# Latent attention and retrieval: operations moved between steps, two operands split in two parts

## The edit

In the retrieval the fp32 score product becomes three fp32r products; `x_norm` is split by ScalarE (high) and GpSimd (low), `score_w` once in the setup. In the latent attention the inverse sums are kept as a high and a low part, on partitions 0 to 7 and 32 to 39 of one fp32r tile, and one fp32r product with a doubled 0/1 matrix spreads both. The inverting, turning and copying of the sums, the ternary products, and the transposing of the next rows are issued one step later or so; ScalarE copies chunk 3 of the probabilities ahead of the exp of its step, not behind it; TensorE turns the inverse sums before it turns the probabilities of the step.

```diff
@@ retrieve_experts
-        score_w = sb("b_score_w", [P, C, 2 * H * K])
+        score_hi = sb("b_score_hi", [P, C, 2 * H * K], F32R)
+        score_lo = sb("b_score_lo", [P, C, 2 * H * K], F32R)
...
+            def split_norm_low(j):
+                pool.wait_ge(xnh_ready.sem, xnh_ready.at(j, 1))
+                pool.tensor_tensor(xn_lo[:, :, :], x_norm[:, :, :], xn_hi[:, :, :].bitcast(F32), ALU.subtract) \
+                    .then_inc(xnl_ready.sem, 1)
...
                 if more:
+                    split_norm_low(j + 1)
                     split_low(j + 1)
...
             def scores(j, t):
                 if t == 0:
-                    pe.wait_ge(xn_ready.sem, xn_ready.at(j, 1))
+                    pe.wait_ge(xnl_ready.sem, xnl_ready.at(j, 1))
                 pe.wait_ge(topk_read.sem, topk_read.at(j, t + 1 - 1))
                 for a in range(2):
                     for c in range(C):
-                        last = pe.matmul(sim_b[a][:, :], x_norm[:, c, t * P:(t + 1) * P],
-                                         score_w[:, c, a * H * K:(a + 1) * H * K], start=(c == 0), stop=(c == C - 1))
+                        rows, cols = slice(t * P, (t + 1) * P), slice(a * H * K, (a + 1) * H * K)
+                        last = three_pass(pe, sim_b[a][:, :], xn_hi[:, c, rows], xn_lo[:, c, rows],
+                                          score_hi[:, c, cols], score_lo[:, c, cols], c == 0, c == C - 1)
...
                 last.then_inc(xn_ready.sem, 1)
+                act.wait_ge(xn_ready.sem, xn_ready.at(j, 1))
+                act.activation(xn_hi[:, :, :], x_norm[:, :, :], ACT.Copy).then_inc(xnh_ready.sem, 1)
@@ attend_latents
-        pair_of = sb("c_pair_of", [2 * T, T, 2, DH])
-        inv_rows = sb("c_inv_rows", [2 * T, P])
+        pair_of = sb("c_pair_of", [PART + 2 * T, T, 2, DH], F32R)
+        inv_rows = sb("c_inv_rows", [PART + 2 * T, P], F32R)
...
-        INVERT = {(2, 1): 0, (4, 1): 1, (6, 1): 2}
-        TURN_INV = {(2, 2): 0, (4, 2): 1, (7, 1): 2}
-        COPY_INV = {(2, 3): 0, (4, 3): 1, (7, 2): 2}
+        INVERT = {(2, 2): 0, (4, 2): 1, (6, 2): 2}
+        TURN_INV = {(2, 3): 0, (4, 3): 1, (7, 2): 2}
+        COPY_INV = {(3, 0): 0, (5, 0): 1, (7, 3): 2}
         SPREAD = {(3, 0): 0, (5, 0): 1, (7, 3): 2}
...
+        TERNARY, FINISH = {(1, 3): 0, (2, 0): 1}, {(2, 0): 0, (2, 1): 1}
+        TURN_ROWS = {(6, 3): 0, (7, 0): 1}
...
                         if hh == 0:
                             unit(j, 10 + t)
+                        if (hh, t) in TURN_INV:
+                            turn_inverses(j, TURN_INV[hh, t], prev, more)
                         turn_and_weigh(hh, t)
                         if prev and (hh, t) == (1, 0):
                             ternary_rows(j - 1)
-                        if prev and hh == 1 and t >= 2:
-                            ternary_product(j - 1, t - 2)
-                        if (hh, t) in TURN_INV:
-                            turn_inverses(j, TURN_INV[hh, t], prev, more)
+                        if prev and (hh, t) in TERNARY:
+                            ternary_product(j - 1, TERNARY[hh, t])
...
-                        if more and hh == 6 and t >= 2:
-                            turn_rows(j + 1, t - 2)
+                        if more and (hh, t) in TURN_ROWS:
+                            turn_rows(j + 1, TURN_ROWS[hh, t])
...
@@ attend_latents, ScalarE
                     for t in range(T):
+                        take_chunks(j, hh, t, (3,))
                         weigh_probs(j, hh, t)
...
-                        take_chunks(j, hh, t)
+                        take_chunks(j, hh, t, (1, 2, 4))
...
-                        if more and (hh, t) in ((6, 2), (6, 3)):
-                            take_rows(j + 1, t - 2)
-                        if more and (hh, t) == (7, 0):
+                        if more and (hh, t) in TURN_ROWS:
+                            take_rows(j + 1, TURN_ROWS[hh, t])
+                        if more and (hh, t) == (7, 1):
                             take_rows(j + 1, C)
@@ attend_latents, VectorE
-                dve.tensor_copy(inv_rows[:, :], sum_b[1][0:2 * T, 0:P]).then_inc(inv_rows_kept.sem, 1)
+                dve.tensor_copy(inv_rows[0:2 * T, :], sum_b[1][0:2 * T, 0:P]).then_inc(inv_hi_kept.sem, 1)
+                dve.wait_ge(inv_hi_kept.sem, inv_hi_kept.at(j, c + 1))
+                dve.tensor_tensor(inv_rows[PART:PART + 2 * T, :], sum_b[1][0:2 * T, 0:P], inv_rows[0:2 * T, :].bitcast(F32),
+                                  ALU.subtract).then_inc(inv_rows_kept.sem, 1)
...
-                        if more and (hh, t) == (7, 1):
+                        if more and (hh, t) == (7, 2):
                             split_low(j + 1)
...
+            dve.wait_ge(sel_made.sem, 2)
+            dve.tensor_scalar(inv_rows[:, :], ident[0:PART + 2 * T, :], 0.0, None, ALU.mult).then_inc(sel_made.sem, 1)
+            wide = pair_of[:, :, :, :].rearrange("k t e d -> k (t e d)")
+            for t in range(T):
+                last = dve.tensor_scalar(wide[:, t * P:(t + 1) * P], ident[0:PART + 2 * T, :], 0.0, None, ALU.mult)
+            last.then_inc(sel_made.sem, 1)
+            dve.wait_ge(sel_made.sem, 4)
+            for row in (0, PART):
+                last = dve.tensor_copy(pair_of[row:row + 2 * T, :, :, :], pair_ones[:, :, :, :])
+            last.then_inc(sel_made.sem, 1)
```

More of the change, by code:

```diff
@@ L534, in retrieve_experts @@
         x_norm = sb("b_x_norm", [P, C, R])
+        xn_hi, xn_lo = sb("b_xn_hi", [P, C, R], F32R), sb("b_xn_lo", [P, C, R], F32R)
         x_rows = sb("b_x_rows", [P, T, D])
@@ L557, in retrieve_experts @@
         raw_in, xn_ready = sig("b_raw_in", 16), sig("b_xn", 1, 1)
+        xnh_ready, xnl_ready = sig("b_xnh", 1), sig("b_xnl", 1)
         xh_ready, xl_ready = sig("b_xh", 1), sig("b_xl", 1, 1)
@@ L652, in turn @@
                 assert chain.n == (2 * POOL_TILE if more else 0), chain.n
+            split_norm_low(0)
             split_low(0)
@@ L682, in _ @@
                         pe.wait_ge(s_act.sem, 6 + n - 3)
-                        pe.wait_ge(s_dve.sem, n - 3)
+                        pe.wait_ge(s_dve.sem, 2 * C + n - 3)
                     for k in range(4):
@@ L688, in _ @@
             pe.wait_ge(s_act.sem, 6 + n)
-            pe.wait_ge(s_dve.sem, n)
+            pe.wait_ge(s_dve.sem, 2 * C + n)
             def scores(j, t):
                 if t == 0:
-                    pe.wait_ge(xn_ready.sem, xn_ready.at(j, 1))
+                    pe.wait_ge(xnl_ready.sem, xnl_ready.at(j, 1))
                 pe.wait_ge(topk_read.sem, topk_read.at(j, t + 1 - 1))
@@ L778, in _ @@
                     act.wait_ge(s_tr.sem, 2 + 2 * a + c + 1)
-                    act.activation(score_w[:, c, a * H * K:(a + 1) * H * K], bank[2 + 2 * a + c][:, :], ACT.Copy) \
+                    act.activation(score_hi[:, c, a * H * K:(a + 1) * H * K], bank[2 + 2 * a + c][:, :], ACT.Copy) \
                         .then_inc(s_act.sem, 1)
@@ L844, in _ @@
         def _(dve):
+            for a in range(2):
+                for c in range(C):
+                    dve.wait_ge(s_act.sem, 2 + 2 * a + c + 1)
+                    cols = slice(a * H * K, (a + 1) * H * K)
+                    dve.tensor_tensor(score_lo[:, c, cols], bank[2 + 2 * a + c][:, :], score_hi[:, c, cols].bitcast(F32), ALU.subtract) \
+                        .then_inc(s_dve.sem, 1)
             n = 0
@@ L1013, in attend_latents @@
     SCALE = DH ** -0.5
+    PART = 32
     ident, neghalf = cst["ident"], cst["neghalf"]
@@ L1059, in attend_latents @@
         invs = sb("c_invs", [P, H * T])
-        pair_of = sb("c_pair_of", [2 * T, T, 2, DH])
-        inv_rows = sb("c_inv_rows", [2 * T, P])
+        pair_of = sb("c_pair_of", [PART + 2 * T, T, 2, DH], F32R)
+        inv_rows = sb("c_inv_rows", [PART + 2 * T, P], F32R)
         inv_cols = sb("c_inv_cols", [P, N])
+        pair_ones = inv_cols[0:2 * T, :].rearrange("k (t e d) -> k t e d", t=T, e=2)
         stats = sb("c_stats", [P, T, 6])
@@ L1079, in attend_latents @@
         inv_done, inv_turned, inv_rows_kept = sig("c_inv", CH), sig("c_inv_turned", CH), sig("c_inv_rows_kept", CH)
+        inv_hi_kept = sig("c_inv_hi_kept", CH)
         inv_spread, inv_kept = sig("c_inv_spread", CH, 1), sig("c_inv_kept", CH, 1)
@@ L1201, in _ @@
             chain.link(pool.memset(ones[:, :], 1.0))
-            pool.memset(pair_of[:, :, :, :], 1.0).then_inc(sel_made.sem, 1)
+            pool.memset(pair_ones[:, :, :, :], 1.0).then_inc(sel_made.sem, 1)
             pool.wait_ge(sel_made.sem, 1)
-            pool.affine_select(out=pair_of[:, :, :, :], in_=pair_of[:, :, :, :], compare_op=ALU.is_equal, fill=0.0,
+            pool.affine_select(out=pair_ones[:, :, :, :], in_=pair_ones[:, :, :, :], compare_op=ALU.is_equal, fill=0.0,
                                base=0, pattern=[[-1, T], [-T, 2], [0, DH]], channel_multiplier=1).then_inc(sel_made.sem, 1)
@@ L1489, in _ @@
             pe.wait_ge(s_act.sem, SETUP_ACT)
```

(8 more changed lines are left out.)

## What the kernel has to compute

```python
# retrieval: x is [4096 rows, 256], w_q [2*8*128, 256], keys [8, 64, 2, 128]
q = (xn @ w_q.T).reshape(b, n, 2, h, kd).transpose(2, 0, 1, 3, 4)
sim = jnp.einsum('pbnhd,hkpd->pbnhk', q, keys)
s, i = jax.lax.top_k(sim, k)
...
# latent attention: 8 batches, 512 latent rows, 512 + 64 keys, 8 heads of 64
sim = jnp.einsum('bhqd,bhfd->bhqf', q * scale, k)
alphas = jax.nn.softmax(sim, axis=-1)
out = jnp.einsum('bhqf,bhfd->bhqd', alphas, v)
out = out.transpose(0, 2, 1, 3).reshape(b, Nz, H * Dh)
x = x + out @ Wout
# last layer: a weight of -1, 0, 1 times a scale
x = x + jnp.einsum('bsi,oi->bso', layernorm(x), w_ternary * scale)
```

## Baseline

| what | value |
|---|---|
| median of 3 runs | 2216.79 us (2216.56 to 2216.93) |
| the profiled execution's own time | 2216.49 us |
| its span | 2214.8 us |
| TensorE (PE) busy | 2051.6 us, 93% |
| TensorE weight loads (PEld) busy | 1672.8 us, 76% |
| VectorE (DVE) busy | 1589.0 us, 72% |
| ScalarE (ACT) busy | 819.4 us, 37% |
| GpSimd (POOL) busy | 417.6 us, 19% |

### Profiler output for the unedited kernel

The page is one execution under the profiler, slowest core; times in us unless marked ns, Lnnn a source line. Parts: engine busy times, 40 slices in busy tenths (PEclk is TensorE's granted clock), DMA queues, the critical chain, the costliest instruction groups (busy, mean ns, idle before and its releaser), DMA issues. The chain is left out here.

```text
span 2214.8 us, 41537 instructions
## 1 busy us (share of the span) xinstructions
PE 2051.6 (93%) x14630; PEld 1672.8 (76%) x14630; DVE 1589.0 (72%) x4704; ACT 819.4 (37%) x1563; POOL 417.6 (19%) x428
## 2 busy tenths in 40 slices
PE   5667899999999999999999997899999999999997
PEld 3445889898988998898989897667666666766575
DVE  5764788888888888888888885666565656656553
ACT  4432221122212221122112220665655556565553
POOL 4423233113321333123311330000000000000000
PEclk9877999999999999999999999899999999999999
DMA  5550000000000000000000001202111010101100
GB/s 163 179 180 25 1 15 15 7 8 15 15 12 3 15 15 15 7 8 15 15 7 8 15 10 54 70 11 58 33 34 47 19 47 28 48 24 51 38 20 10
DMA packets 60437, 75.39 MB, mean 34 GB/s; under 512 B 5024, under 2 KB 47264, under 8 KB 60320
## 3 DMA queue, kind: packets, MB, share of 16 engines
q1 hardware_dynamic: 58144, 70.01, 10.4%
q10 hardware_dynamic: 2176, 4.19, 0.5%
HBM read 40.64 MB, written 16.78 MB: 26 GB/s over the span
## 5 line engine op out<-in xcount | busy, mean ns | idle before, releaser
L744 PE MATMUL b_bank<-key_up,key_rows 128*128 128x256 f32 x2048 | 451.1, 380 | 0.4 <-DVE key_rows L960 0.4
L744 PEld LDWEIGHTS b_bank<-key_up,key_rows 128*128 128x128 f32 x2048 | 388.3, 190 | 65.5 <-issue 14.3
L56 PE MATMUL b_bank<-b_x_hi,b_key_lo 128*128 128x256 f32 x1024 | 291.0, 284 | 10.0 <-ACT key_rows L810 10.0
L1675 DVE TENSOR_REDUCE c_nmax<-c_score 128x1 f32<-128x576 f32 x256 | 191.4, 748 | 140.2 <-PE c_score L1328 139.1
L57 PE MATMUL b_bank<-b_x_lo,b_key_hi 128*128 128x256 f32 x1024 | 286.1, 279 | 0.0
L58 PE MATMUL b_bank<-b_x_hi,b_key_hi 128*128 128x256 f32 x1024 | 286.1, 279 | 0.0
L1554 ACT ACTIVATE c_probs<-c_score,c_nmax 128x576 f32<-128x576 f32 x256 | 189.6, 741 | 232.4 <-DVE c_nmax L1675 193.2
L735 PE MATMUL b_bank<-b_weigh_v,b_hot_u 128*128 128x64 f16 x4096 | 234.3, 247 | 0.2 <-DVE key_rows L960 0.2
L735 PEld LDWEIGHTS b_bank<-b_weigh_v,b_hot_u 128*128 128x128 f16 x4096 | 230.1, 125 | 3.3 <-issue 0.3
L1346 PEld LDWEIGHTS c_turn<-ident,c_probs 128*128 128x128 f32 (+1 forms) x1280 | 140.2, 135 | 116.7 <-issue 71.9
L805 ACT ACTIVATE b_expo<-b_delta 128x64 f32<-128x64 f32 x32 | 8.2, 256 | 591.7 <-DVE b_coords L888 591.7
(11 more groups left out here) (223 smaller groups left out, 3344.7 us busy)
## 6 DMA issues: line engine op xcount, KB each, us to landing
c_q_parts<-c_q_parts SPq DMA_DIRECT2D x64, 256.0 KB, 3.7
a_xa<-in_x_dram SPq DMA_DIRECT2D x8, 512.0 KB, 3.6
a_xr<-in_x_dram SPq DMA_DIRECT2D x8, 512.0 KB, 5.1
key_rows<-in_L_ffn_key_in_dram SPq DMA_DIRECT2D x8, 512.0 KB, 4.9
key_up<-in_L_ffn_key_out_dram SPq DMA_DIRECT2D x8, 512.0 KB, 5.9
x_rows<-a_x SPq DMA_DIRECT2D x8, 512.0 KB, 3.8
x_norm_t<-a_xt ACTq DMA_DIRECT2D x8, 512.0 KB, 2.8
b_x_raw<-x_norm_t SPq DMA_DIRECT2D x16, 256.0 KB, 2.7
```

Source lines behind the costliest of these rows:

```text
L56: pe.matmul(out, w_lo, x_hi, start=start, stop=False)
L744: last = pe.matmul(up_b[t][:, 0:D], gated[:, v, t * P:(t + 1) * P], key_up[:, v, :], start=(v == 0), stop=(v == NV - 1))
L1675: dve.tensor_reduce(out=nmax[:, k:k + 1], in_=score_v[k % 2], op=ALU.max, axis=AXXY, negate=True).then_inc(max_done.sem, 1)
```

## Measured

Faster: a run takes 1.6% less time than it did.

The changed kernel took 2182.45 us (2181.7 to 2182.7, 4 runs) against 2216.86 us before (2216.56 to 2217.31, 4 runs): a ratio of 0.9844, 95% interval 0.9827 to 0.9861. That is 34.4 us less, inside the stated range and 2.6 us from its upper end; 59 us less had been forecast. The span of the profiled execution fell from 2214.8 to 2180.9 us, by 33.9 us.

What follows compares the result with a forecast made beforehand. TensorE, busy 93% of the span, was taken to set the time in both stages. From 2217 us: retrieval -17, spreading products -19, moves -26, setup +3, giving 2158 us, range 2135 to 2185.

Steps and rivals of the forecast that it cites:

- the largest term: Latent attention: the moves recover about 60% of TensorE's waits of at most 43 us over the stage, 26 us.
- four waits of TensorE: Latent attention: rows 8.8, probability copies 8.5, ternary parts 6.2, inverses 3.7 us over about five batches; 5.4 us a batch.
- The spread: Latent attention: four fp32 spreading products, 1.08 us, become fp32r at 0.45 to 0.5; 0.6 us saved four times a batch, 19 us.
- the right risk: Latent attention: two dependent VectorE operations before the spreading product, and the early copy, stall TensorE over 1 us; slower: 0.04.
- both terms: Retrieval: shorter score products save 0.65 us on each of 32 tiles, 21 us; the cast costs perhaps 4 us; net 17 us.
- a cast among the gelus: Retrieval: ScalarE's cast, about 0.6 us, may cost TensorE 0.2 to 0.4 us a block; stalling gelus 2 us was the adverse case.

## Looking back

### Why the prediction came out near, and where its sum failed

**What made the kernel faster.** Two shorter products on a busy TensorE, and two moves, one of which had to be there for the second product to pay. The scores of the retrieval, in three fp32r passes in place of fp32, made each of its blocks 0.92 us shorter (71.93 to 71.01 us); that part alone took 9.8 us off the kernel. The rest came in the latent attention, whose batch went from 98.0 to 95.0 us. The spreading of the inverse sums as two-part fp32r takes 0.59 us in place of 1.08, four times a batch, 1.96 us. Yet alone, with all operations at their old steps, it left the kernel at 2216.24 us against 2217.16, and its batch at 97.4 us where the clock held. Moving operations alone made the batch 1.05 us shorter, and 9.3 us came off the kernel. Alone the three parts give 20.0 us; together they give 34.4 us.

The forecast was 2158 us in a range of 2135 to 2185, and 2182.45 us lie 2.6 us inside it. That the number stayed in the range owes something to luck, because the largest term, 26 us for the moves, rests on a reading that did not hold.

**The step that failed: the waits of TensorE were added up and taken as 60% recoverable.** The prediction counted four waits of TensorE, 43 us over the stage, and booked 26 us for the moves. The moves alone measured 9.3 us. The ternary product shows why. It waited for the low part of its rows, up to 1.2 us each time. Issued a step later it did not wait, and the scores of step (1,3) began 1.95 us earlier. But VectorE computes that low part directly ahead of the maximum of step (1,2), and exp waits for that maximum. VectorE in the kernel before, then ScalarE's exp with what it waited for:

```profile
1730.77 1.28 DVE L1759 TENSOR_TENSOR c_r_lo<-c_sum,c_r_hi 128x512 fp32r<-128x512 f32 x2
1731.96 0.75 DVE L1675 TENSOR_REDUCE c_nmax<-c_score 128x1 f32<-128x576 f32 x1
```

```profile
1732.74 0.74 ACT L1554 ACTIVATE c_probs<-c_score,c_nmax 128x576 f32<-128x576 f32 x1 [1.63 <-DVE c_nmax L1675]
```

The same in the changed kernel:

```profile
1712.46 1.28 DVE L1788 TENSOR_TENSOR c_r_lo<-c_sum,c_r_hi 128x512 fp32r<-128x512 f32 x2
1713.66 1.41 DVE L1701 TENSOR_REDUCE c_nmax<-c_score 128x1 f32<-128x576 f32 x2
```

```profile
1714.44 0.74 ACT L1579 ACTIVATE c_probs<-c_score,c_nmax 128x576 f32<-128x576 f32 x1 [1.63 <-DVE c_nmax L1701]
```

Exp of step (1,2) starts 13.7 us after the batch's first scores before (1732.74 - 1719.02) and 13.8 us after (1714.44 - 1700.68): it had not moved at all, and the scores of step (2,0) need it. TensorE left one wait and came to others for the same queue of VectorE. The move also put VectorE's finishing of the product's second half (0.74 us) a step later, ahead of the maximum of step (2,2) and of the inverse sums, and TensorE waits 0.70 us for these sums in step (2,3), where it does not with the old steps. So the 1.95 us were gone by step (3,0), which began 0.43 us later than in the kernel before (23.42 against 22.99 us into the batch). The later steps of the inverse sums have a share in this: with those of the first two groups back at their old steps, step (3,0) began at 22.9 us. With this product and its finishing alone put back at their old steps the changed kernel was 5.2 us faster (2177.23 against 2182.45 us) and its batch 0.76 us shorter: the move was a loss. Product and finishing were not put back one by one.

**The move of the next rows is what the moves gained by.** TensorE waited 1.76 us for the normalised rows. In the trace of the changed kernel step (6,3) gains 1.87 us on step (6,2), and 0.67 us is given back by step (7,1). Those 1.2 us net are read from the traces; no run undid this move alone. The kernel with the moves alone agrees: its batch is 0.12 us behind that of the kernel before at step (6,2), and 1.07 us ahead at step (7,1). The copy of a chunk ahead of exp gave nothing: with it put back behind exp the kernel took 2181.36 us.

**The spread: right for the whole, wrong as an independent term.** The prediction gave it 0.6 us a spread and 19 us in all; the products are 0.49 us shorter each, 15.7 us. It treated this as sure in any schedule. At the old step the new two-part copy stands ahead of a maximum that is on the path, 0.61 us in place of 0.19 us, and most of the spread's saving returned as a wait for the probability copy (0.57 us in place of 0.15). The start times of the steps say how much: the first two spreads of a batch gain 0.18 us together at the old steps (step (6,2) at 53.43 us in place of 53.61) and 0.91 us with the moves (52.82 in place of 53.73). From step (7,1) to the next batch, where the other two lie, it is 0.44 against 0.98 us. These are the 1.3 us a batch that the parts give together and not apart. With the inverting, turning and copying of the sums of the first two groups put back at their old steps in the changed kernel the batch is 0.57 us longer; that run does not separate the copy from the other two. So the prediction named the right risk, the two dependent operations, and attached it to the wrong schedule: it is at the old steps that they cost, and in the changed kernel no wait stands ahead of the spreading products.

**The retrieval: both terms came out, and one was left out.** It was counted as 0.65 us a tile, 21 us, less 0.2 to 0.4 us a block, 4 us, for a cast among the gelus. Measured by the up products behind each tile it is 0.64 and 0.65 us a tile, and 0.37 us a block are given back; 0.28 us of that lie where the cast holds up a gelu and so a down product. The blocks were 14.0 us shorter in all, not 17. What was not counted is the first block: its scores wait 3.9 us for the low part of the normalised rows, where 1.9 us of another wait stood. All that lies ahead of the loop grew by 4.2 us in the profiled runs. Of these 1.8 us stand already in the stage ahead of the retrieval, which the change does not touch, and runs of other versions differ there by such amounts.

**The clock is a rival that was checked.** A batch of the spread alone in which TensorE's granted clock fell (0.89 and 0.69 in two windows of 4 us) took 99.0 us, one in which it held 97.4. The kernel before has one such batch of 99.65 us; the changed kernel has none among its inner ones. That moves about 1.6 us in the measured difference, not the 3 us of every batch. The Trainium skill, in "TensorE: Matmul & The Clock Gate", section "The HAM clock gate", says that the clock is held at half its rate by default and that activity releases it. The trace agrees in this: the clock falls about 1.2 us after the end of the wait of 1.76 us for the next rows (a mean of 0.89 over 4 us, with the last part at half rate, puts the fall at about 1779.1 us, and the wait ends at 1777.86). But five of the six inner batches of the kernel before have the same wait and no fall.

### What to carry to other kernels

Before a wait is booked as gain, look at what the engine needs next and whether the same queue produces it: if the next thing is set by the same producer, the wait only changes its name, and work moved to a later step can make it worse. Compare the start times of the same step in both traces rather than sums of waits; they show where a gain arises and where it is given back. Take them at an instruction that the change does not touch: the start of the changed product itself gave 0.56 and 0.46 us a tile where the stream was 0.64 us shorter, and a delay of 0.28 us stood in no list of waits. And an operation that becomes two on a producing engine belongs behind, not ahead of, the operation on the path; here most of what a shorter consumer saved was lost until that was done.

### What the runs showed of the hardware that had not been expected

- An fp32 product of 512 columns costs 0.86 us (3.43 us for four) and an fp32r one 0.23 us, a factor of 3.7. With 128 columns four fp32 products take 1.08 us and four fp32r ones 0.59 us from the first one's start to the next instruction's, a factor of 1.8 only. The Trainium skill, in "FP8 and Floating Point Precision", section "TensorE Precision Notes", counts four passes for true fp32; the wide products agree with that, the narrow ones do not reach it.
- A wait of TensorE of 1.76 us stood ahead of a fall of the granted clock in three of the six inner batches of one kernel and in one of the kernel before, with the same instructions in each batch. Each fall cost 1.6 us. The granted levels are 1.2 and 2.4 GHz, so windows such as 0.69 are a mixture of both.
- Three parts that were faster by 9.8, 0.9 and 9.3 us alone were faster by 34.4 us together. About 9 us of the surplus are the 1.3 us a batch of the spread that pays only beside the moves. Some 3 us more are the clock in the profiled runs: three falls in that of the spread alone against one in that of the kernel before and none in that of the changed kernel. Where the remaining 2 us come from was not measured.
